# A two-layer attention kernel: GpSimd's subtractions wait for x and the k diagonals, ScalarE scales and rounds x, the q tiles stand between the film chunks, and the warm-up is longer

## The chip, the cores and the metric

The kernel runs on all 8 NeuronCores of one Trainium2 chip, one batch element on each, with no exchange between them. The metric is the device time of the slowest core, in microseconds (us). The cores stand in two dies of four.

## The reference, cut to what matters

Per batch element x is 512 rows of 512 columns. Two conditioned attention layers follow each other. Each is:

```python
xn = layernorm(x) * scale + bias
q, k, v = xn @ Wq + bq, xn @ Wk + bk, xn @ Wv + bv   # masked rows: k far down, v zero
q = softmax(q over the columns of a head); k = softmax(k over the 512 rows)
att = k^T v per head;  y = q att                     # 16 heads in layer 0, 8 in layer 1
scale, shift = split(silu(emb) @ W_emb + b_emb)      # W_emb: 1024 x 1024, "film"
h = silu(layernorm(y) * (1 + scale) + shift) @ W_out + b_out
x = x + h
```

All of it is float32. The kernel keeps the precision by splitting each operand of a product into a rounded high part and a low part, which is the rest (value minus high part), and adding three products.

## The kernel before, in words

x is worked on in 4 tiles of 128 rows. A product of one tile with one weight matrix is 12 matmuls of 128 by 512: high x by high weight, high x by low weight, low x by high weight, over 4 chunks each (`product`, L365). For the first product of all, the low weights come last.

**Who makes the parts.** ScalarE (ACT) rounds the weights (`high_weights`, L943), scales the turned x (`scale_x`, L955), scales v by its mask (`mask_v`, L968) and takes the exponentials of k (`exp_k`) and of q (`exp_q`, L984). GpSimd (POOL) makes the low weights (`low_weights`, L1093), the reciprocal roots of the variances (`x_factor` L1075, `y_factor` L1080), and adds the output bias to x (`bias_residual`, L1112). VectorE (DVE) has the moments (L598 to L602) and the normalising (`normalise_x`, L606), in layer 0 the rounding of turned x (L612, L616) and two pieces of the first k weights (L631, L638), the low part of x (L623), the running maximum of k (`raise_k_max`), the diagonals that shift k (`make_k_shift`, L693 to L705), half of the film product (`weight_film`, L762 and L767, 8 chunks), and the maximum and shift of q (`take_q`, L715 and L717).

**The order.** Every engine runs a list written out by hand. Each instruction waits on counting semaphores and blocks all that is behind it on its engine. TensorE (PE) in layer 0: transposes of x tile 0, a few warm-up matmuls on zeros, k of the four tiles with the transposes of the next x tile between (`between`, at the third matmul), v of tile 0, transpose of the k maximum, v of tile 1, `shift_k` (L431, waits for the diagonals), v of tile 2, v of tile 3, the film parts (L507), `attention` (L482), then q of the tiles with their transposes (L371) and the `attend` products. Layer 1 differs only in small swaps. `attention` waits for `v_ready` of all four tiles, so for ACT's `mask_v(layer, 3)`.

**Where ACT puts the output weights.** In both layers ACT's list is: `exp_k` of four tiles, `mask_v(layer, 2)`, the four `high_weights(layer, O, c)`, and only then `mask_v(layer, 3)`. In layer 0 the eight roundings of layer 1's k and v weights follow, and then `exp_q(0, 0)`.

**The loads.** All loads go out on one queue, SyncE's (SP), in the order of `RAW_PARTS`, into 5 slots of 1 MB. A load into a used slot waits until the last user of the load five places before it is done. The output weights of layer 0 take the slot of Wq of layer 0, those of layer 1 (`in_L_cond_W_out`) the slot of Wq of layer 1, so these two lines decide when they go out:

```python
else:
    sp.wait_ge(w_low_ready[part_before], CHUNKS * (layer_before + 1))
```

Here `part_before` is Q in both cases: each output-weight load is issued when POOL has done its fourth low part of that layer's q weights.

## Time and profile before

| what | value |
|---|---|
| median of 3 runs | 160.01 us (158.65 to 161.03) |
| the profiled execution, its own time | 157.62 us |
| its span (slowest core, core 1) | 155.8 us |
| spans of the 8 cores | 152.0 to 155.8 us |
| busy: PE, DVE, POOL, ACT | 135.8, 105.7, 80.3, 73.3 us |
| DMA: bytes, mean rate | 19.79 MB, 127 GB/s |

A row of a timeline has: start us, busy us, engine, line, operation, output and inputs, shapes, count of merged instructions, and in brackets how long the engine stood idle before it and what ended that. A busy time of several merged instructions is their total. A row of the chain of waits has start, length, engine, tile, line. "SPq" is SyncE issuing a load.

### The profile page before, as it was taken

What the parts mean: (1) busy time and instruction counts of PE and PEld (TensorE: products, weight loads), DVE (VectorE), ACT (ScalarE), POOL (GpSimd) and SP (SyncE); (2) the same over time, 40 slices, a digit from 0 to 9 for tenths busy, and PEclk for the clock granted to TensorE, in tenths of its full rate; (3) what the DMA queues carried; (4) which work ended last, traced back from release to release, by engine and by line L of the source; (5) the groups of instructions that cost most, each with busy time, mean ns of one, the idle gap of its engine ahead of it and who ended that gap; (6) DMA issues with size and microseconds to landing.
All of it is one profiled execution on the core that took longest, in us unless ns stands there. A gap on an engine that the chain in (4) does not pass through costs nothing.

```text
span 155.8 us, 2359 instructions; the slowest of 8 cores (152.0 to 155.8 us)
## 1 busy us (share of the span) xinstructions
PE 135.8 (87%) x861; PEld 108.4 (70%) x861; DVE 105.7 (68%) x210; ACT 73.3 (47%) x148; POOL 80.3 (52%) x95
## 2 busy tenths in 40 slices
PE   7467999996969939989699999985999999897893
PEld 7355788685628738788477888664868778885692
DVE  0659957344999983689979864479516638699812
ACT  3142279536375171286396559504370122465640
POOL 4443298999999999101454233993074001014250
PEclk9955699899999999999999999997799999999999
DMA  4898998999879939990000000035000000000123
GB/s 106 154 282 172 355 141 104 299 395 321 290 189 233 329 99 347 313 355 38 0 0 0 4 0 0 0 58 216 0 0 2 4 0 0 0 0 0 67 72 135
DMA packets 10819, 19.79 MB, mean 127 GB/s; under 512 B 1076, under 2 KB 1460, under 8 KB 10808
## 3 DMA queue, kind: packets, MB, share of 16 engines
q1 hardware_dynamic: 10808, 19.64, 43.6%
q8 instruction: 7, 0.11, 0.3%
q14 instruction: 4, 0.03, 0.1%
HBM read 18.59 MB, written 1.05 MB: 126 GB/s over the span
## 4 chain that ended last, share of the span: by engine, by line
PE 41%; DVE 21%; DMA 13%; SPq 10%; ACT 7%; issue 3%; POOL 2%; DVEq 0%
PE psum_w L365 20%; DMA raw_weights<-in_L_cond_film_emb_W 13%; PE psum_k L365 8%; DVE film_shift_rows L762 6%; PE psum_t L371 4%; PE psum_k L495 3%; ACT turned L995 3%; DVE normed L830 2%; SPq L294 2%; DVE normed L813 2%; SPq L309 2%; POOL turned_low L1087 2%; PE psum_w L456 2%; SPq L302 1%; SPq L305 1%
## 5 line engine op out<-in xcount | busy, mean ns | idle before, releaser
L1080 POOL TENSOR_TENSOR y_rstd<-y_var,minus_half 128x1 f32<-128x1 f32 x8 | 4.5, 561 | 36.7 <-DVE y_var L826 36.7
L955 ACT ACTIVATE turned<-psum_t,params 128x128 f32<-128x128 f32 x32 | 12.1, 459 | 11.8 <-PE psum_t L371 11.8
L762 DVE SCALAR_TENSOR_TENSOR film_shift_rows<-raw_weights,emb_cols,film_shift_rows 128x512 f32<-128x512 f32 x14 | 16.7, 1191 | 0.6
L995 ACT ACTIVATE turned<-psum_t,film_shift,film_scale 128x128 f32<-128x128 f32 x32 | 12.1, 463 | 8.2 <-PE psum_t L371 8.1
L1093 POOL TENSOR_TENSOR w_low_o<-raw_weights,w_high_o 128x512 fp32r<-128x512 f32 x8 | 11.0, 1400 | 7.3 <-ACT w_high_o L943 7.3
L1075 POOL TENSOR_TENSOR x_rstd<-x_var,minus_half 128x1 f32<-128x1 f32 x8 | 5.6, 695 | 16.0 <-DVE x_var L602 16.0
L1093 POOL TENSOR_TENSOR w_low_q<-raw_weights,w_high_q 128x512 fp32r<-128x512 f32 x8 | 10.4, 1327 | 5.0 <-ACT w_high_q L943 5.0
L984 ACT ACTIVATE q<-q 128x512 f32<-128x512 f32 x8 | 5.1, 632 | 16.7 <-DVE q L717 16.7
L365 PE MATMUL psum_k<-w_high_k,turned_high 128*128 128x512 f32 x32 | 10.8, 437 | 1.9 <-DVE turned_high L612 1.9
L968 ACT ACTIVATE v<-psum_w,v_mask 128x512 f32<-128x512 f32 x8 | 5.5, 692 | 13.1 <-PE psum_w L365 13.1
L715 DVE TENSOR_REDUCE q_max<-psum_w 128x16 f32<-128x512 f32 (+1 forms) x8 | 5.5, 687 | 9.0 <-PE psum_w L456 9.0
L1112 POOL TENSOR_TENSOR x_rows<-x_rows,bias_o 128x512 f32<-128x512 f32 x8 | 11.4, 1452 | 0.1
L371 PE MATMUL psum_t<-ident,normed 128*128 128x128 f32 x60 | 9.8, 288 | 1.6 <-DVE normed L830 1.3
L371 PEld LDWEIGHTS psum_t<-ident,normed 128*128 128x128 f32 x60 | 7.1, 146 | 4.7 <-DVE normed L830 3.0
L1093 POOL TENSOR_TENSOR w_low_v<-raw_weights,w_high_v 128x512 fp32r<-128x512 f32 x8 | 10.3, 1312 | 0.1
L365 PE MATMUL psum_w<-w_high_v,turned_high 128*128 128x512 f32 x32 | 9.9, 433 | 0.0
L1093 POOL TENSOR_TENSOR w_low_k<-raw_weights,w_high_k 128x512 fp32r<-128x512 f32 x7 | 9.7, 1405 | 0.4 <-DVE w_high_k L631 0.4
L365 PE MATMUL psum_w<-w_high_o,turned_high 128*128 128x512 f32 (+1 forms) x32 | 8.3, 383 | 1.6 <-ACT turned_high L1001 1.2
L1087 POOL TENSOR_TENSOR turned_low<-turned,turned_high 128x512 fp32r<-128x512 f32 x6 | 7.6, 1273 | 3.7 <-ACT turned_high L1001 3.7
L365 PE MATMUL psum_k<-w_high_k,turned_low 128*128 128x512 f32 x32 | 9.3, 417 | 0.0
L495 PE MATMUL psum_k<-att,qT 128*128 128x132 f32 x64 | 9.1, 286 | 0.0
L606 DVE TENSOR_SCALAR normed<-x_rows,x_moments,x_rstd 128x512 f32<-128x512 f32 x8 | 7.2, 902 | 2.8 <-POOL x_rstd L1075 2.6
(135 smaller groups left out, 337.7 us busy)
## 6 DMA issues: line engine op xcount, KB each, us to landing
raw_weights<-in_L_cond_film_emb_W SPq DMA_DIRECT2D x4, 1024.0 KB, 18.9
raw_weights<-in_L_cond_W_emb SPq DMA_DIRECT2D x4, 1024.0 KB, 9.8
raw_weights<-in_L_cond_Wv SPq DMA_DIRECT2D x2, 1024.0 KB, 9.7
raw_weights<-in_L_cond_Wq SPq DMA_DIRECT2D x2, 1024.0 KB, 12.8
x_rows<-in_x SPq DMA_DIRECT2D x4, 256.0 KB, 7.0
raw_weights<-in_L_cond_Wk SPq DMA_DIRECT2D x4, 256.0 KB, 7.3
raw_weights<-in_L_cond_film_out_W SPq DMA_DIRECT2D x1, 1024.0 KB, 7.9
raw_weights<-in_L_cond_Wk SPq DMA_DIRECT2D x1, 1024.0 KB, 7.0
```

What stands on the lines that cost most here:

```text
L365: mm = pe.matmul(bank[:, columns], lhs[:, t, c, :], pairs, start=(c == 0 and n == 0), stop=(m != Q and c == CHUNKS - 1 and n == 2))
L371: mm = pe.transpose(psum_t[:, bank, c, :], tile[:, t, c * P:(c + 1) * P], ident[:, :])
L495: mm = pe.matmul(y_bank(t)[:, g, 0:BCOLS], qT[:, t, g, :], att_of[layer][:, g, :], start=True, stop=True)
L606: dve.tensor_scalar(normed[:, t, :], x_rows[:, t, :], x_moments[:, t, 0:1], x_rstd[:, t:t + 1], ALU.subtract, ALU.mult).then_inc(xn_ready, 1)
L715: dve.tensor_reduce(q_max[:, t, 0:heads], by_head, AX_X, ALU.max).then_inc(q_max_done, 1)
L762: dve.scalar_tensor_tensor(out=film_shift_rows[:, :], in0=weights, scalar=scale, in1=film_shift_rows[:, :], op0=ALU.mult, op1=ALU.add)\
L955: act.activation(turned[:, t, c, :], first_xT(c) if first else psum_t[:, t % 2, c, :], ACT.Identity, scale=params[:, layer, LN_SCALE + c:L ...
L995: act.activation(turned[:, t, c, :], psum_t[:, t % 2, c, :], ACT.Silu, scale=film_scale[:, layer, c:c + 1], bias=film_shift[:, layer, c:c ...
L1075: pool.tensor_tensor(x_rstd[:, t:t + 1], x_var[:, t:t + 1], minus_half[:, :], ALU.pow)\
L1087: pool.tensor_tensor(low, full, high, ALU.subtract).then_inc(g_low_ready[1], 1)
L1093: pool.tensor_tensor(w_low[m][:, c, :], slot[:, c, :], w_high[m][:, c, :], ALU.subtract)\
L1112: pool.tensor_tensor(x_rows[:, t, :], x_rows[:, t, :], bias_o[:, layer, :], ALU.add)\
```

## The change

**Warm-up.** 19 zero matmuls instead of 11 at the start, 8 instead of 4 after the first transposes, and 3 new ones before the fourth matmul of the first product.

**DVE, start of layer 0.** The roundings of whole x tiles 1 to 3 and of the third chunk of the first k weights leave DVE. Its list of the remaining operations is reordered: two casts of x tile 0 come before the moments of tile 1, the other two right after them; the fourth k chunk's rounding and subtraction come after the moments of tile 2 and the normalising of tile 2.

**ACT, start of layer 0.** It takes what left DVE. `scale_x(0, 0)` comes before the second k chunk, which waits for its load, instead of after it.

**POOL.** `low_weights(0, K, (0,))` waits for x tile 0 normalised, `low_weights(0, K, (1, 2))` for tile 1. Of the low q weights of layer 0 chunks 1 to 3 wait for the k diagonals; in layer 1 all four do.

**DVE, both layers.** `take_q(layer, 0)` and `take_q(layer, 1)` come before the last and between the last two film chunks, instead of after both.

```diff
-WARM_UP = (11, 4)
+WARM_UP = (19, 8, 3)
...
-                    project_k(0, 0, (EARLY, lambda: turn_x(0, 1)))
+                    project_k(0, 0, {EARLY: lambda: turn_x(0, 1), CHUNKS - 1: lambda: warm_up(WARM_UP[2])})
...
-            def high_of_x(t):
-                dve.wait_ge(xT_scaled, CHUNKS * nth(0, t))
-                dve.tensor_copy(turned_high[:, t, :, :], turned[:, t, :, :]).then_inc(x_high_ready, 1)
...
                     normalise_x(0, 0)
+                    high_of_first_x(range(CHUNKS // 2))
                     x_moments_of(0, 1)
-                    high_first_k(2)
-                    high_of_first_x(range(CHUNKS // 2))
+                    high_of_first_x(range(CHUNKS // 2, CHUNKS))
                     normalise_x(0, 1)
-                    high_of_first_x(range(CHUNKS // 2, CHUNKS))
-                    high_first_k(3)
                     low_of_x(0, 0)
                     x_moments_of(0, 2)
+                    high_first_k(3)
+                    normalise_x(0, 2)
                     low_first_k(3)
-                    high_of_x(1)
-                    normalise_x(0, 2)
                     low_of_x(0, 1)
                     x_moments_of(0, 3)
                     make_masks()
-                    high_of_x(2)
...
-                weight_film(layer, range(EMB_CHUNKS - 2, EMB_CHUNKS))
+                take_q(layer, 0)
                 add_film(layer)
-                take_q(layer, 0)
+                weight_film(layer, (EMB_CHUNKS - 2,))
                 take_q(layer, 1)
+                weight_film(layer, (EMB_CHUNKS - 1,))
                 take_q(layer, 2)
...
                     high_weights(0, K, 0)
+                    scale_x(0, 0)
                     high_weights(0, K, 1)
-                    scale_x(0, 0)
+                    high_weights(0, K, 2)
                     scale_x(0, 1)
+                    high_of_x(0, 1)
                     scale_x(0, 2)
+                    high_of_x(0, 2)
                     high_weights(0, V, 0)
+                    scale_x(0, 3)
+                    high_of_x(0, 3)
                     high_weights(0, V, 1)
-                    scale_x(0, 3)
...
             x_factor(0, 0)
+            pool.wait_ge(xn_ready, 1)
             low_weights(0, K, (0,))
             x_factor(0, 1)
+            pool.wait_ge(xn_ready, 2)
             low_weights(0, K, (1, 2))
             x_factor(0, 2)
...
-            low_weights(0, Q)
+            low_weights(0, Q, (0,))
+            pool.wait_ge(k_diagonals_ready, 1)
+            low_weights(0, Q, range(1, CHUNKS))
             low_of_bias_q()
...
                     spread_masks(layer)
+                    pool.wait_ge(k_diagonals_ready, layer + 1)
                     low_weights(layer, Q)
```

## Rows read from the trace of the kernel before

**Rows 1.** Span and mean granted TensorE clock of two cores.

```profile
core 1: 155.8 us, clock 0.951
core 4: 153.5 us, clock 0.989
```

**Rows 2.** The chain of waits, core 1, around layer 1's k shift.

```profile
102.24 0.70 DVE k_top L693
...
104.06 1.20 DVE k_top L698
...
105.29 1.73 DVE k_shift_diagonals L705
...
107.06 1.90 PE psum_k L431 x4
```

**Rows 3.** Timeline of layer 1, core 1: low q weights, output-weight load, its rounding, attention.

```profile
96.08 5.45 POOL L1093 TENSOR_TENSOR w_low_q<-raw_weights,w_high_q 128x512 fp32r<-128x512 f32 x4 [4.96 <-ACT w_high_q L943]
...
101.56 0.37 SPq L294 DMA_DIRECT2D raw_weights<-in_L_cond_W_out  x1
...
113.09 2.17 ACT L943 CAST w_high_o<-raw_weights 128x512 fp32r<-128x512 f32 x4
...
115.98 2.09 PE L482 MATMUL psum_k<-v,k_exp 128*64 128x66 f32 x64
```

**Rows 4.** SyncE's own waits, core 1, 90 to 120 us: total, times, longest.

```profile
SPq L294 <- POOL w_low_q L1093: 38.9, 1, 38.9
```

**Rows 5.** Loads: count, size, us from issue to landing, slowest core.

```profile
raw_weights<-in_L_cond_W_out SPq DMA_DIRECT2D x1, 1024.0 KB, 6.8
```

**Rows 6.** The same load on core 0.

```profile
raw_weights<-in_L_cond_W_out SPq DMA_DIRECT2D x1, 1024.0 KB, 5.0
```

**Rows 7.** Timeline of core 4: k-maximum reduce and attention of layer 1.

```profile
101.59 0.69 DVE L693 TENSOR_REDUCE k_top<-psum_t 128x4 f32<-128x512 f32 x1 [0.83 <-PE psum_t L422]
...
113.62 2.09 PE L482 MATMUL psum_k<-v,k_exp 128*64 128x66 f32 x64
```

**Rows 8.** Timeline, core 1: a small two-input operation with POOL idle.

```profile
67.97 0.16 DVE L794 TENSOR_TENSOR film_scale<-film_sums,params 128x4 f32<-128x4 f32 x1
```

**Rows 9.** Timeline of layer 0, core 1, from the k maximum to the first q transpose.

```profile
32.69 0.69 DVE L693 TENSOR_REDUCE k_top<-psum_t 128x4 f32<-128x512 f32 x1 [2.60 <-PE psum_t L422]
...
35.95 0.37 SPq L294 DMA_DIRECT2D raw_weights<-in_L_cond_film_out_W  x1
35.98 0.69 DVE L705 TENSOR_TENSOR k_shift_diagonals<-ident_pairs,k_top 128x512 fp32r<-128x512 f32 x1
...
39.23 6.39 POOL L1112 TENSOR_TENSOR x_rows<-x_rows,bias_o 128x512 f32<-128x512 f32 x4
...
43.83 2.18 ACT L943 CAST w_high_o<-raw_weights 128x512 fp32r<-128x512 f32 x4 [2.66 <-DMA raw_weights<-in_L_cond_film_out_W]
...
51.74 3.28 DVE L762 SCALAR_TENSOR_TENSOR film_shift_rows<-raw_weights,emb_cols,film_shift_rows 128x512 f32<-128x512 f32 x2
...
54.05 2.18 ACT L943 CAST w_high_v<-raw_weights 128x512 fp32r<-128x512 f32 x4 [3.36 <-DMA raw_weights<-in_L_cond_Wv]
...
57.15 0.66 PE L371 MATMUL psum_t<-ident,q 128*128 128x128 f32 x4 [2.36 <-ACT q L984]
```

**Rows 10.** Timeline of the start, core 1: moments of tile 1, normalising of tile 2, warm-up.

```profile
1.05 4.53 PE L530 MATMUL psum_k<-q 128*128 128x128 f32 x22 [1.05 <-DVE q L850]
...
8.88 0.69 DVE L598 BATCH_NORM_STATS2 x_stats<-x_rows 128x6 f32<-128x512 f32 x1 [1.08 <-DMA x_rows<-in_x]
...
17.13 0.55 DVE L606 TENSOR_SCALAR normed<-x_rows,x_moments,x_rstd 128x512 f32<-128x512 f32 x1
```

**Rows 11.** Timeline of core 4: normalising of tile 0, k-maximum reduce of layer 0.

```profile
7.94 1.48 DVE L606 TENSOR_SCALAR normed<-x_rows,x_moments,x_rstd 128x512 f32<-128x512 f32 x1 [0.75 <-POOL x_rstd L1075]
...
31.86 0.69 DVE L693 TENSOR_REDUCE k_top<-psum_t 128x4 f32<-128x512 f32 x1 [2.43 <-PE psum_t L422]
```

**Rows 12.** Core 1 in stretches: busy time of each engine, then the granted clock, DMA share and rate.

```profile
108.00:112.00 4.00, 4.00 (x14) 3.29 (x13) 3.19 (x5) 2.15 (x4) 0.00 (x0) 0.66 0.02 4
```

More of the change, by code:

```diff
@@ L357, in product @@
                     for c in range(CHUNKS):
-                        if between and n * CHUNKS + c == between[0]:
-                            between[1]()
+                        if between and n * CHUNKS + c in between:
+                            between[n * CHUNKS + c]()
                         if n == 0 and first_high:
@@ L538, in _ @@
                     warm_up(WARM_UP[1])
-                    project_k(0, 0, (EARLY, lambda: turn_x(0, 1)))
-                    project_k(0, 1, (EARLY, lambda: turn_x(0, 2)))
-                    project_k(0, 2, (EARLY, lambda: turn_x(0, 3)))
+                    project_k(0, 0, {EARLY: lambda: turn_x(0, 1), CHUNKS - 1: lambda: warm_up(WARM_UP[2])})
+                    project_k(0, 1, {EARLY: lambda: turn_x(0, 2)})
+                    project_k(0, 2, {EARLY: lambda: turn_x(0, 3)})
                     pe.wait_ge(mask_most_ready, 1)
@@ L551, in _ @@
                 else:
-                    project_k(layer, 0, (EARLY, lambda: turn_x(layer, 1)))
-                    project_v(layer, 0, (EARLY, lambda: turn_x(layer, 2)))
-                    project_k(layer, 1, (EARLY, lambda: turn_x(layer, 3)))
+                    project_k(layer, 0, {EARLY: lambda: turn_x(layer, 1)})
+                    project_v(layer, 0, {EARLY: lambda: turn_x(layer, 2)})
+                    project_k(layer, 1, {EARLY: lambda: turn_x(layer, 3)})
                     project_k(layer, 2)
@@ L581, in _ @@
                 attend(layer, 3)
-                project_out(layer, 0, (MIDDLE, lambda: turn_y(layer, 1)))
-                project_out(layer, 1, (MIDDLE, lambda: turn_y(layer, 2)))
+                project_out(layer, 0, {MIDDLE: lambda: turn_y(layer, 1)})
+                project_out(layer, 1, {MIDDLE: lambda: turn_y(layer, 2)})
                 turn_y(layer, 3)
@@ L874, in _ @@
                     raise_k_max(0, 0)
-                    high_of_x(3)
                     low_of_x(0, 3)
```

## The prediction

> **What bounds the kernel now.** I read the chain of waits first. Most of it is TensorE (PE), with two stretches in which PE stands because VectorE (DVE) is late. In layer 1 the k shift is one of them: two reads of a 128 by 4 table and one 128 by 512 product take from 102.24 to 107.01 us [rows 2], although a small operation with GpSimd (POOL) idle takes 0.16 us [rows 8] and the product 0.69 us at 35.98 [rows 9]. In that time POOL subtracts or adds without pause [rows 3]. So far the change aims at the right place.
>
> Then I read who waits for the operation that is moved. POOL's low q weights are not only an operand of PE: SyncE's queue stands 38.9 us for them [rows 4], and issues the load of layer 1's output weights at 101.56, right behind the fourth, which ends at 101.53 [rows 3]. That load takes 6.8 us on core 1 and 5.0 us on core 0 [rows 5, 6]. It lands at 108.4, and ScalarE (ACT) rounds it only from 113.09 [rows 3], so there are 4.7 us of slack. Attention starts 2.9 us after this rounding begins (115.98 less 113.09), because the mask of v tile 3 stands behind the four roundings in ACT's list.
>
> In layer 0 the same load has no slack: ACT stands 2.66 us for it until 43.83 [rows 9]. There PE stands again at the first q transpose, at 57.15, until ACT has taken the exponential.
>
> **The change, part by part.**
>
> *Layer 1, POOL waits for the diagonals.* The tables shrink to 0.16 us, one each 0.2: the reduce ends at 102.93, the two tables at 103.04 and 103.24, the product runs from 103.44 to 104.13 instead of ending at 107.01. PE is free from its v product at about 104.8 (12 matmuls from 101.96), so the shift starts there and not at 107.06 [rows 2]: 2.3 us sooner. But POOL starts its four subtractions at 104.2 instead of 96.08. DVE's film chunks now run beside them. Four POOL operations of this shape beside film chunks took 6.39 us at 39.23 [rows 9], the four q ones mostly without took 5.45 [rows 3]. I take 6.4, as film chunks start right after the diagonals. SyncE then issues the load at 110.6, it lands after 6.8 at 117.4, and attention starts 2.9 later, at 120.3. Before it was 115.98: 4.3 us later on core 1. On core 4 the reduce is at 101.59 and attention at 113.62 [rows 7]; the same steps (1.9, 6.4, 6.8, 2.9) give 119.6, 6.0 later. The 4.7 us of slack are what hid the load until now. Bounds: 5.45 and 5.0 us instead of 6.4 and 6.8 make it 2.8 less; nothing speaks for more than 1 us over.
>
> The Trainium skill (SBUF — State Buffer, section "Who interferes with whom") says that the engine that comes second for the shared port is blocked for the whole operation of the first. By that rule one film chunk of 0.8 and one subtraction of 1.3 would make pairs of 2.1 and four of them 8.4 us, and attention would come 2 us later still. The row has 6.39, so the row is used.
>
> The Trainium skill (DMA: Bandwidth & Descriptors, section "Anatomy of one DMA — SWDGE (gpsimd) path") puts a transfer at about 2.0 us plus its bytes at 436 GB/s, 4.4 us for this load. By it attention would be 2.4 us sooner on core 1. The traces have 5.0 to 6.8, so this too is left to the rows.
>
> *The clock.* In 108 to 112 us the granted clock of core 1 is 0.66 of the upper level of 2.4 GHz [rows 12], after PE stood 2.3 us for the shift. Reduce to attention takes 13.74 us on core 1 and 12.03 on core 4 [rows 3, 7]: the lower level costs 1.7 us. With the change PE has nothing left from about 112 (film part done) until 120.3, over 8 us, so I take 1.7 us on every core, behind attention. Bounds 0 and 3.4 (twice). The sums: core 1 +6.0, core 4 +7.7.
>
> *Layer 0, three of four subtractions wait.* Reduce at 32.69, the same 0.5 us pause behind it, then tables and product alone: diagonals at 35.0 instead of 36.67, 1.7 us sooner. POOL's last q subtraction ends at 38.8 (three of 1.24, the film quarter lands only at 38.64 here) instead of 35.92, and the output-weight load is issued 2.9 us later than 35.95. On cores where film work is there at once it is 4 us. Part of that the queue hides, as the load stands behind a film quarter. Attention, 2.9 us after 43.83, comes 0 to 2.9 us later. PE then needs 8.0 us to the first q transpose, 54.7 to 57.6, against 57.15 today [rows 9].
>
> *`take_q` ahead of two film chunks.* This takes 3.28 us at 51.74 [rows 9] from DVE's way to the first q tile. What is late next is ACT: it rounds v weights from 54.05, when they land, to 56.23, and only then comes the exponential, so the transpose starts at 56.95 at best. Gain 0.2 us. Together layer 0's middle gives -0.2 to +0.5; I take 0 on core 1 and +0.5 on core 4. In layer 1 PE does not stand at this transpose: nothing.
>
> *The start.* Tile 0's normalising shrinks from 1.48 to 0.55 us [rows 10, 11]. On core 1 tile 1's moments wait for their load at 8.88 either way; its normalised tile is there at 11.2 (1.1 for moments and variance, 0.6 factor, 0.55). Then POOL does two subtractions (1.36 each, from rows 3), with a DVE operation of 0.7 ahead and a cast of 0.4 between, and only then tile 2's factor: that tile's normalising starts at 15.5 instead of 17.13 [rows 10]. The fourth piece of the low k weights comes behind it now, so of the 1.6 us I keep 1.1 to the k maximum of layer 0. On core 4 tile 0 is late (7.94). The two casts wait for POOL's subtraction, so tile 1's moments cannot start before 7.94 + 0.55 + 1.4 + 0.4, 10.3: 1.4 later than on core 1, and the k maximum at 33.0 instead of 31.86 [rows 11]: +1.1. Bounds -1.6 and +1.5. ACT's new casts have its idle time as cover.
>
> *Warm-up.* 11 matmuls take 4.53 us [rows 10]; 8 more end at 7.3 to 8.8 us, which is where the first transposes come. At worst 0.5 us, covered by the load of tile 1 at 8.88; it may hold the upper clock level. I take 0, with -0.5 to +0.5.
>
> **Sum.** Core 1: 155.8 - 1.1 + 0 + 6.0 = 160.7. Core 4: 153.5 + 1.1 + 0.5 + 7.7 = 162.8 [rows 1], and that one is now the slowest: 7.0 over 155.8. On the profiled execution's 157.62 us this makes 164.6, on the median of 160.01 it makes 167.0. The profiled execution lies 2.4 below the median, as some clock losses are in the median that the change makes general. I forecast 166.
>
> **The rivals.** A difference of 2% (3.2 us: 156.8 to 163.2) is about what a measurement of this kernel can tell from none.
>
> - *Forecast: the output-weight load, issued late, holds attention in layer 1.* For: rows 3 and 4, and ACT's list. Against: nothing in the trace. 166 (163.2 to 169), chance 0.60.
> - *Layer 0's load is not hidden either.* Place: attention of layer 0. It decides once the load lands over 3 us later, so that PE's 8.0 us to the transpose end last. Film work beside the subtractions (1.1 more) and a loss of clock (1.7) add 3 us, and core 4's start may add 1: 170. Chance 0.15.
> - *The same load, at its lower bounds.* 5.45 and 5.0, no clock loss: core 4 has +3.2 in layer 1 instead of 7.7, 153.5 + 1.1 + 0.5 + 3.2 = 158.3; with the median's 4.2 over the span, 162.5. Chance 0.13, within 2%.
> - *Faster: the load is not what attention waits for.* That needs it to be on chip by 109, against 110.6 for its issue alone. Then the freed port counts in full: core 1 -1.1 - 1.7 - 2.3 - 1.7 = 149.0, core 4 153.5 + 1.1 - 1.7 - 2.2 = 150.7, so 155. It decides from an issue before 103. Chance 0.06.
> - *The change does not do what it says:* the small operations are long for another reason than POOL. Then the shift stays at 107.06 and POOL waits for 107.01: the load is 2.9 us later again, 168. Chance 0.06.
>
> So faster 0.06, within 2% 0.13, slower 0.81. The range 161 to 171 takes in the slower cases and the lower bounds; it leaves out the faster case and some 0.1 at the ends.
>
> **What would show it.** In the changed profile: SyncE's issue of layer 1's output weights 8 to 10 us behind the k-maximum reduce (before 0.7 us ahead of it); ACT idle before `w_high_o` on that load in layer 1, by 4 us or more; PE idle before attention by some 8 us; a granted clock under 1 behind it; the tables at 0.16 us each. In layer 0 the first q transpose within 1 us of its old distance to the k maximum, with ACT's v roundings ending last. I am wrong if that load lands before ACT has masked v tile 2, or if POOL's order lets the fourth subtraction end by 105.

## The result, and the profile after

The changed kernel takes 165.95 us at the median (4 runs), against 159.33 us for the kernel before in the same comparison (4 runs). The ratio is 1.0435, with a 95% interval of 1.0368 to 1.0502: slower by 6.9 us. One disturbed execution (177.39 us) is left out of the ratio. The profiled execution took 165.88 us, on a span of 164.1. The slowest core is core 3, not core 4 as the sum had it (compare [rows 1]):

```profile
core 1: 157.8 us, clock 0.967
...
core 3: 164.1 us, clock 0.948
core 4: 159.0 us, clock 0.967
```

The chain of waits of core 3, in order of time (start us, us, what), has a stretch without a releaser ahead of attention in both layers. "issue" is TensorE (PE) standing in front of the matmul that follows:

```profile
43.48 6.29 issue
49.77 2.04 PE psum_k L482 x128
51.81 4.51 PE psum_w L365 x12
57.32 2.59 PE psum_w L365 x12
...
114.92 7.05 issue
121.97 3.79 PE psum_k L482 x64
125.76 3.38 PE psum_w L365 x12
130.14 2.59 PE psum_w L365 x12
```

In both layers the work right behind the stretch runs long: attention takes 2.04 us in layer 0 and 3.79 in layer 1, against 1.29 and 2.09 on every core before, and the twelve q matmuls behind it 4.51 and 3.38 us, the next twelve 2.59.

What PE waits for is in the timeline of layer 1, here of core 1 (start, busy, engine, line, operation, idle time before and its end):

```profile
100.26 0.17 DVE L692 TENSOR_TENSOR k_top<-k_top,params 128x4 f32<-128x4 f32 x1
100.65 0.69 DVE L701 TENSOR_TENSOR k_shift_diagonals<-ident_pairs,k_top 128x512 fp32r<-128x512 f32 x1
101.42 6.50 POOL L1090 TENSOR_TENSOR w_low_q<-raw_weights,w_high_q 128x512 fp32r<-128x512 f32 x4 [13.08 <-DVE k_shift_diagonals L701]
107.95 0.37 SPq L294 DMA_DIRECT2D raw_weights<-in_L_cond_W_out  x1
113.33 2.18 ACT L936 CAST w_high_o<-raw_weights 128x512 fp32r<-128x512 f32 x4 [7.13 <-DMA raw_weights<-in_L_cond_W_out]
115.41 0.68 ACT L961 ACTIVATE v<-psum_w,v_mask 128x512 f32<-128x512 f32 x1
116.19 3.79 PE L482 MATMUL psum_k<-v,k_exp 128*64 128x66 f32 x64 [7.13 <-issue]
```

Against [rows 2, 3]: the tables are short, the diagonals start 1.2 us behind the k-maximum reduce (99.46) instead of 3.05. But GpSimd's (POOL) four subtractions start only there, SyncE (SP) issues the load behind the fourth, and ScalarE (ACT) stands 7.13 us for it. The mask of the last v tile, and so attention, comes behind.

The clock in the stretches of that core (us busy and instructions of PE, its weight loads, VectorE (DVE), ACT and POOL, then granted clock, DMA share, GB/s) is 1.00 until PE stops, then it falls. 0.50 is the lower of its two levels, 1.2 GHz:

```profile
108.00:112.00 4.00, 1.06 (x9) 0.15 (x8) 2.72 (x3) 0.00 (x0) 4.00 (x3) 1.00 0.68 206
112.00:116.00 4.00, 0.00 (x0) 0.00 (x0) 0.00 (x0) 2.67 (x5) 3.69 (x4) 0.67 0.15 56
116.00:120.00 4.00, 3.81 (x65) 3.72 (x65) 0.00 (x0) 0.09 (x1) 2.96 (x3) 0.50 0.02 4
```

Layer 0 is the surprise. Core 3 there:

```profile
33.88 0.69 DVE L701 TENSOR_TENSOR k_shift_diagonals<-ident_pairs,k_top 128x512 fp32r<-128x512 f32 x1
34.66 4.83 POOL L1090 TENSOR_TENSOR w_low_q<-raw_weights,w_high_q 128x512 fp32r<-128x512 f32 x3 [2.25 <-DVE k_shift_diagonals L701]
39.51 0.37 SPq L294 DMA_DIRECT2D raw_weights<-in_L_cond_film_out_W  x1
39.93 0.50 SPq L294 DMA_DIRECT2D raw_weights<-in_L_cond_Wk  x1
46.91 2.18 ACT L936 CAST w_high_o<-raw_weights 128x512 fp32r<-128x512 f32 x4 [7.48 <-DMA raw_weights<-in_L_cond_film_out_W]
60.25 0.66 PE L371 MATMUL psum_t<-ident,q 128*128 128x128 f32 x4
```

The load goes out 6.8 us behind the reduce (32.70), 3.1 before. Layer 1's k weights go out 0.4 us behind it, where before there were 5.6 us between the two (41.50 and, in [rows 9], 35.95, on core 1). The load is used 7.4 us after its issue. And the first q transpose has no idle time ahead of it any more: PE now gets there last, where before it stood 2.36 us [rows 9].

Cutting each core's time at the same events gives the table of the stages (medians over the 8 cores, us, from the timelines of the profiled executions; a median of differences need not be the difference of medians):

| stage | before | after |
|---|---|---|
| moments of x tile 0 to k-maximum reduce, layer 0 | 26.3 | 25.5 |
| reduce to attention, layer 0 | 12.6 | 15.9 |
| attention to first q transpose, layer 0 | 10.8 | 10.5 |
| q transpose to reduce, layer 1 | 45.1 | 45.1 |
| reduce to attention, layer 1 | 12.8 | 16.7 |
| attention to first q transpose, layer 1 | 8.8 | 10.6 |
| from there to the end of the span | 31.1 | 31.1 |

### The profile page after: what moved, and what is told of

Same layout as the page of the kernel before. It is cut to its first block, busy times and chain, and to the rows that moved or that the text cites. A ratio compares the mean times of both kernels' runs of the same rounds, so it can differ in the third digit from the quotient of the medians.

```text
span 164.1 us, 2422 instructions; the slowest of 8 cores (157.8 to 164.1 us)
## 1 busy us (share of the span) xinstructions
PE 138.9 (85%) x891; PEld 112.6 (69%) x891; DVE 101.1 (62%) x206; ACT 75.3 (46%) x152; POOL 81.0 (49%) x95
## 4 chain that ended last, share of the span: by engine, by line
PE 54%; POOL 12%; issue 11%; DVE 10%; ACT 6%; DMA 4%; POOLq 0%
PE psum_w L365 31%; PE psum_k L365 7%; DMA x_rows<-in_x 4%; PE psum_t L371 4%; PE psum_k L482 4%; POOL w_low_v L1090 3%; PE psum_k L495 3%; ACT turned L988 3%; POOL w_low_k L1090 3%; PE psum_t L507 2%; DVE normed L826 2%; POOL x_rstd L1072 2%; PE psum_w L456 2%; DVE normed L809 2%; POOL turned_low L1084 2%
## 5 line engine op out<-in xcount | busy, mean ns | idle before, releaser
L758 DVE SCALAR_TENSOR_TENSOR film_shift_rows<-raw_weights,emb_cols,film_shift_rows 128x512 f32<-128x512 f32 x14 | 20.7, 1480 | 0.5
L1090 POOL TENSOR_TENSOR w_low_q<-raw_weights,w_high_q 128x512 fp32r<-128x512 f32 x8 | 12.6, 1601 | 15.3 <-DVE k_shift_diagonals L701 15.3
L948 ACT ACTIVATE turned<-psum_t,params 128x128 f32<-128x128 f32 x32 | 12.1, 456 | 11.9 <-PE psum_t L371 10.4
L482 PE MATMUL psum_k<-v,k_exp 128*32 128x34 f32 (+1 forms) x192 | 5.8, 272 | 13.3 <-issue 13.3
L482 PEld LDWEIGHTS psum_k<-v,k_exp 128*32 128x32 f32 (+1 forms) x192 | 5.6, 183 | 15.1 <-issue 15.1
L988 ACT ACTIVATE turned<-psum_t,film_shift,film_scale 128x128 f32<-128x128 f32 x32 | 12.1, 459 | 8.2 <-PE psum_t L371 8.1
L1090 POOL TENSOR_TENSOR w_low_v<-raw_weights,w_high_v 128x512 fp32r<-128x512 f32 x8 | 11.3, 1446 | 0.1
L1109 POOL TENSOR_TENSOR x_rows<-x_rows,bias_o 128x512 f32<-128x512 f32 x8 | 11.1, 1413 | 0.1
L936 ACT CAST w_high_o<-raw_weights 128x512 fp32r<-128x512 f32 x8 | 4.4, 614 | 14.5 <-DMA raw_weights<-in_L_cond_film_out_W 7.5
L365 PE MATMUL psum_k<-w_high_k,turned_high 128*128 128x512 f32 x32 | 10.5, 421 | 0.3 <-DVE w_high_k L627 0.2
L530 PE MATMUL psum_k<-q 128*128 128x128 f32 x60 | 9.8, 334 | 1.0 <-DVE q L846 1.0
L365 PE MATMUL psum_w<-w_high_q,turned_high 128*128 128x512 f32 x32 | 10.5, 456 | 0.0
L530 PEld LDWEIGHTS psum_k<-q 128*128 128x128 f32 x60 | 9.4, 246 | 1.1 <-DVE q L846 1.0
L1090 POOL TENSOR_TENSOR w_low_o<-raw_weights,w_high_o 128x512 fp32r<-128x512 f32 x8 | 9.9, 1264 | 0.2 <-ACT w_high_o L936 0.2
## 6 DMA issues: line engine op xcount, KB each, us to landing
raw_weights<-in_L_cond_Wk SPq DMA_DIRECT2D x1, 1024.0 KB, 10.3
```

The costliest lines, as they stand in the source:

```text
L365: mm = pe.matmul(bank[:, columns], lhs[:, t, c, :], pairs, start=(c == 0 and n == 0), stop=(m != Q and c == CHUNKS - 1 and n == 2))
L482: mm = pe.matmul(att_psum(layer)[of_head, g, :], k_exp[:, t, at:at + width], v_of(layer)[:, t, g * (P // width) + h, :], start=(t == 0), s ...
L530: pe.matmul(psum_k[:, TILES - 1, 0:P], idle, idle, start=True, stop=True)
L758: dve.scalar_tensor_tensor(out=film_shift_rows[:, :], in0=weights, scalar=scale, in1=film_shift_rows[:, :], op0=ALU.mult, op1=ALU.add)\
L948: act.activation(turned[:, t, c, :], first_xT(c) if first else psum_t[:, t % 2, c, :], ACT.Identity, scale=params[:, layer, LN_SCALE + c:L ...
L988: act.activation(turned[:, t, c, :], psum_t[:, t % 2, c, :], ACT.Silu, scale=film_scale[:, layer, c:c + 1], bias=film_shift[:, layer, c:c ...
```

## The experiments

All are edits of the changed kernel unless said otherwise, and all ratios are to the kernel before, run beside it on the same chip. "The wait" is GpSimd's wait for the diagonals. The stage figures are medians over the cores, as above.

### Taking out the wait of layer 1

```diff
                     spread_masks(layer)
-                    pool.wait_ge(k_diagonals_ready, layer + 1)
                     low_weights(layer, Q)
```

> The changed kernel without GpSimd's wait for the diagonals in layer 1 alone. Theory A (the wait delays the load of layer 1's output weights and that load holds attention): the load is issued within 1 us of the k-maximum reduce again, the distance from the reduce to attention falls from a median of 16.7 us over the cores to 12 to 13.7 (the tables are long again), and from attention to the end it falls from 39.7 to 37.9 on cores that keep the clock. That is 4 to 5.7 us off 166, so 160 to 162, about 161, with layer 0 unchanged (15.9 us from reduce to attention). Theory B (something else in the change holds attention in layer 1, the reordered film chunks for instance): the distance stays at 15 us or more, and the time at 164 to 166.

Measured: 159.55 us, ratio 1.0003 (0.9952 to 1.0055). Timeline of core 4 in layer 1:

```profile
102.65 0.37 SPq L294 DMA_DIRECT2D raw_weights<-in_L_cond_W_out  x1
103.36 0.69 DVE L689 TENSOR_REDUCE k_top<-psum_t 128x4 f32<-128x512 f32 x1 [0.83 <-PE psum_t L422]
104.16 0.95 DVE L692 TENSOR_TENSOR k_top<-k_top,params 128x4 f32<-128x4 f32 x1
106.37 1.72 DVE L701 TENSOR_TENSOR k_shift_diagonals<-ident_pairs,k_top 128x512 fp32r<-128x512 f32 x1
114.14 2.16 ACT L936 CAST w_high_o<-raw_weights 128x512 fp32r<-128x512 f32 x4
```

The tables are long again, the load goes out 0.7 us ahead of the reduce, and ACT does not stand for it (no bracket). Reduce to attention is 13.7 us at the median, attention to the first q transpose 8.80. This one wait is worth 1.0435 less 1.0003, 4.3% or 6.9 us: as much as the whole loss. Theory A holds. The time is just under its range, though layer 0 has 17.0 us from reduce to attention in this profile.

### Taking out the wait of layer 0

```diff
-            low_weights(0, Q, (0,))
-            pool.wait_ge(k_diagonals_ready, 1)
-            low_weights(0, Q, range(1, CHUNKS))
+            low_weights(0, Q)
```

> The changed kernel without GpSimd's wait in layer 0 alone. In layer 0 the distance from the k-maximum reduce to attention grew from a median of 12.6 to 15.9 us, and that to the first q transpose from 23.7 to 26.5. Theory A (the late issue of the output-weight load by that wait): reduce to attention goes back to 12 to 13.5, reduce to q transpose to 23.5 to 24.5, and the time falls by 2 to 3 us, to about 163.5. Theory B (two 1 MB loads that are now issued within 1 us of each other share the bandwidth, because TensorE comes to the film part sooner in any case, or the new order of film chunks): reduce to attention stays above 14.5 and the time falls by under 1 us, 165 to 166.

Measured: 164.58 us, ratio 1.0335 (1.0258 to 1.0411). Core 1, layer 0:

```profile
34.92 0.37 SPq L294 DMA_DIRECT2D raw_weights<-in_L_cond_film_out_W  x1
40.27 0.37 SPq L294 DMA_DIRECT2D raw_weights<-in_L_cond_Wk  x1
41.50 2.18 ACT L936 CAST w_high_o<-raw_weights 128x512 fp32r<-128x512 f32 x4 [1.56 <-DMA raw_weights<-in_L_cond_film_out_W]
```

Reduce to attention is back at 12.55 us. So the lateness of layer 0 is this wait's, as theory A has it. In the time it gives back 1.0%, 1.6 us, under the 2 to 3 expected, and the intervals of 1.0335 and 1.0435 overlap, so this size is loose. The span is that of one core, and here core 4 has 13.5 us from attention to the first q transpose where the median is 10.5.

### Both waits put into the kernel before

```diff
-            low_weights(0, Q)
+            low_weights(0, Q, (0,))
+            pool.wait_ge(k_diagonals_ready, 1)
+            low_weights(0, Q, range(1, CHUNKS))
...
+                    pool.wait_ge(k_diagonals_ready, layer + 1)
                     low_weights(layer, Q)
```

> The kernel before with the two waits of GpSimd and nothing else of the change. Theory A (the waits are the whole loss, and the rest of the change gives back about 1 us): 167 to 168, reduce to attention 15.5 to 16 us in layer 0 and 16.7 in layer 1. Theory B (the rest of the change has part of the loss, in layer 0 above all): 162 to 165, with under 14.5 us from reduce to attention in layer 0.

Measured: 167.14 us, ratio 1.0468 (1.0364 to 1.0571), with 15.8 us from reduce to attention in layer 0 and 16.7 in layer 1. The waits alone make as large a loss as the whole change (1.0435), so nothing else in it is needed to explain the loss.

### The rest of the change alone

With both of the edits above that take a wait out:

> The changed kernel without either of GpSimd's waits: the kernel before with the new start, the longer warm-up and the q tiles between film chunks alone. Theory A (the start gives 0.8 us, as x tile 0's moments to the k-maximum reduce take 25.5 instead of 26.3 us at the median, and the moved q tiles 0.2, since ScalarE's v roundings are next): 0.5 to 1.2 us below the kernel before, ratio 0.993 to 0.997. Theory B (the freed start is lost again at the first q transpose, which hangs on landings): ratio 0.997 to 1.003. Theory C (the moved q tiles are worth their full 3.3 us of film chunks): ratio 0.98 or under.

Measured without the waits (start, warm-up and q tiles are left): 160.15 us, ratio 0.9927 (0.988 to 0.9974). With the q tiles put back as well:

```diff
+                weight_film(layer, range(EMB_CHUNKS - 2, EMB_CHUNKS))
-                take_q(layer, 0)
                 add_film(layer)
-                weight_film(layer, (EMB_CHUNKS - 2,))
+                take_q(layer, 0)
                 take_q(layer, 1)
-                weight_film(layer, (EMB_CHUNKS - 1,))
                 take_q(layer, 2)
```

> a_no_waits with the q tiles put back behind the last two film chunks, so only the start and the warm-up of the change are left. Its distance to a_no_waits is the worth of the moved q tiles: 0 to 0.4 us by theory A (ScalarE's roundings of layer 1's v weights end last at that transpose), 2 us or more by theory C (VectorE's film chunks do). Against the kernel before: 0.3 to 1 us less.

Measured: 160.74 us, ratio 1.0053 (1.0009 to 1.0097). Of these two only the times are used. The moved q tiles are worth 1.26%, 2.0 us, and the two intervals do not overlap: neither 0.2 (A) nor 3.3 (C). The new start with its warm-up is worth nothing, and by its interval costs 0.1 to 1.0%. Theory A names the right total (0.5 to 1.2 us gained) with the wrong parts. Where the 2.0 us of the q tiles come from was not found out. Against a_no_wait1 (1.0003) the 0.9927 prices layer 0's wait once more, at 0.8%, again with overlapping intervals.

### Attention taken out from behind the load

The wait only costs because ACT's list puts attention's last input behind the load. This moves that input, in both layers, and keeps both waits:

```diff
                 mask_v(layer, 2)
+                mask_v(layer, 3)
                 for c in range(CHUNKS):
                     high_weights(layer, O, c)
-                mask_v(layer, 3)
```

> The changed kernel with ScalarE's mask of v tile 3 ahead of the four roundings of the output weights in both layers, so attention does not stand behind that load; both of GpSimd's waits stay. Theory A (the load holds attention by ScalarE's order alone): attention in layer 1 starts 9 to 10 us behind the reduce instead of 16.7 and TensorE keeps its clock there; what stands next is the exponential of the first q tile, behind the load (17.5 us from the reduce with its four roundings: 13.9 plus 2.2 plus the rest), which TensorE reaches at about the same time, so 5 to 8 us are gained in layer 1 and 0 to 2 in layer 0: 158 to 161, about 159. Theory B (attention is held by something else, as GpSimd's subtractions or the freed port): the time stays within 2 us of 166.

Measured: 155.81 us, ratio 0.9711 (0.9595 to 0.9826). Core 1, layer 1, where the reduce is at 99.79:

```profile
108.27 0.37 SPq L294 DMA_DIRECT2D raw_weights<-in_L_cond_W_out  x1
109.31 2.09 PE L482 MATMUL psum_k<-v,k_exp 128*64 128x66 f32 x64
113.52 2.18 ACT L936 CAST w_high_o<-raw_weights 128x512 fp32r<-128x512 f32 x4 [4.41 <-DMA raw_weights<-in_L_cond_W_out]
```

The load is as late as before this edit, yet attention starts 9.5 us behind the reduce, without idle time, at the full clock (2.09 us). Theory A holds and B falls: the same two waits that cost 7 us are in a kernel that is 10 us faster than the changed one. In layer 0 attention comes 10.6 us behind the reduce on every core, but the first q transpose only 13.0 behind attention. On core 0 the exponential that it needs stands behind ACT's roundings of layer 1's v weights:

```profile
53.09 2.18 ACT L936 CAST w_high_v<-raw_weights 128x512 fp32r<-128x512 f32 x4 [1.28 <-DMA raw_weights<-in_L_cond_Wv]
55.17 0.63 ACT L977 ACTIVATE q<-q 128x512 f32<-128x512 f32 x1
55.85 0.66 PE L371 MATMUL psum_t<-ident,q 128*128 128x128 f32 x4 [0.84 <-ACT q L977]
```

### The freed port by itself

a_mask_first with both waits taken out, so that only the time of the small operations differs.

> The changed kernel with v tile 3 masked ahead of the output-weight roundings (as a_mask_first) and with both of GpSimd's waits taken out. It prices the freed port itself, now that attention does not stand behind the load. Theory A (the waits' own gain is what the trace shows, tables 0.16 instead of 1.2 us and the k shift sooner): reduce to attention is longer than in a_mask_first by 1.5 to 2.5 us in layer 1 (11 to 12 instead of 9.5), and the lower clock comes back behind the idle stretch; in layer 0 attention is 1 us later but the first q transpose up to 2 us sooner, since the loads come sooner. Sum 1 to 3 us slower than a_mask_first's 155.8: about 157.5. Theory B (TensorE has other work or the next wait takes the gain): within 0.7 us of 155.8.

Measured: 156.87 us, ratio 0.9844 (0.9789 to 0.99). Reduce to attention in layer 1 goes from 9.5 back to 13.7 us (12.03 on the cores that keep the clock). In layer 0 attention comes 1.7 us later and the q transpose 1.2 us sooner (22.4 instead of 23.6 behind the reduce). So with the wait of layer 1 attention comes sooner, as it was made for, by 2.5 us and 1.7 more of clock. That is theory A's account of the stages. In the total 1 us is left beside layer 0's opposite sign, and the intervals of 0.9711 and 0.9844 overlap, so the times do not settle between A and B.

### Are the two loads in each other's way?

```diff
             for n in range(1, len(RAW_PARTS)):
+                if RAW_PARTS[n] == ("weights", 1, K):
+                    _, landed, times = raw_slot("weights", 0, O)
+                    sp.wait_ge(landed, times)
                 load_raw(n)
```

> The changed kernel, with SyncE issuing layer 1's k weights only when layer 0's output weights have landed. It tests whether the two 1 MB loads, issued 0.7 to 1.3 us apart in the changed kernel and 5.5 us apart before, slow each other. Theory A (they share the bandwidth): the output weights land 5.2 to 5.6 us after their issue on every core instead of 5.4 to 8.4 (median 6.8), attention of layer 0 comes 1 to 2 us sooner on those cores, and the time is 0.5 to 2 us below 166, about 164.7. Theory B (the long landings are of another origin, the other cores' loads or film quarters still under way): landing still 5.4 to 8 us, time within 0.5 us of 166, or later by 1 us through the later k and v weights.

Measured: 166.88 us, ratio 1.0457 (1.04 to 1.0515). Core 2, layer 0:

```profile
37.75 0.37 SPq L294 DMA_DIRECT2D raw_weights<-in_L_cond_film_out_W  x1
43.61 0.37 SPq L294 DMA_DIRECT2D raw_weights<-in_L_cond_Wk  x1
43.62 2.18 ACT L939 CAST w_high_o<-raw_weights 128x512 fp32r<-128x512 f32 x4 [5.94 <-DMA raw_weights<-in_L_cond_film_out_W]
50.72 2.18 ACT L939 CAST w_high_k<-raw_weights 128x512 fp32r<-128x512 f32 x4 [4.34 <-DMA raw_weights<-in_L_cond_Wk]
56.18 2.18 ACT L939 CAST w_high_v<-raw_weights 128x512 fp32r<-128x512 f32 x4 [3.28 <-DMA raw_weights<-in_L_cond_Wv]
```

From issue to use is 5.3 to 6.2 us (median 5.5) instead of 5.4 to 8.4 (6.8): the two loads do share, 1.3 us at the median of these two profiles. Attention comes 1.2 us sooner. But on core 2 and three others the k and v weights are then so late that the first q transpose takes 12 to 13.7 us from attention. The time does not fall. So theory A is right on the landing and wrong on the time. Sharing is the smaller part of the loss in layer 0 (before, issue to use was 6.4); the later issue is the larger.

Theory B has a part as well: the 1 MB of film weights issued ahead can still be under way. The longest landing of this load in these runs has that beside it, on core 7 of the last kernel below (m_old_warm_up):

```profile
32.98 0.51 SPq L294 DMA_DIRECT2D raw_weights<-in_L_cond_film_out_W  x1
38.53 0.37 SPq L294 DMA_DIRECT2D raw_weights<-in_L_cond_Wk  x1
45.62 2.18 ACT L936 CAST w_high_o<-raw_weights 128x512 fp32r<-128x512 f32 x4 [3.63 <-DMA raw_weights<-in_L_cond_film_out_W]
```

The load takes 12.6 us though the next one goes out 5.6 us behind it. The film weights issued at 27.70 land only at 42.7. On the five cores of that kernel where they land within 3 us of the load's issue it takes 5.9 to 7.2 us.

### The clock behind the idle stretch

28 unused matmuls for PE in layer 1, ahead of attention:

```diff
                 pe.wait_ge(k_exp_ready, nth(layer, TILES - 1))
+                if layer:
+                    warm_up(28)
                 pe.wait_ge(v_ready, nth(layer, TILES - 1))
```

> The changed kernel with 28 idle matmuls of TensorE (128 by 128, results unused) between the last film part and attention in layer 1, put behind the exponentials of k. They fill about 6 of the 7 us that TensorE stands there. Theory A (the idle stretch costs clock behind it): attention takes 2.09 us again instead of up to 3.79 and from attention to the first q transpose 8.8 instead of 10.6 us, so 1.8 us less: 164.2. Theory B (the clock is lost for another reason or comes back by itself as soon): the 10.6 stays, and the time within 0.5 us of 166, or 1 us later if the fillers outlast the load.

Measured: 165.08 us, ratio 1.0346 (1.0275 to 1.0416). Stretches of core 1, where attention starts at 121.83 and ends in 2.09 us (columns as above):

```profile
116.00:120.00 4.00, 4.00 (x39) 4.00 (x38) 0.52 (x1) 0.99 (x2) 3.79 (x4) 1.00 0.57 218
120.00:124.00 4.00, 3.43 (x77) 3.17 (x76) 0.04 (x1) 1.78 (x4) 4.00 (x4) 1.00 0.02 4
```

The clock stays at 1.00. From attention to the first q transpose the seven cores whose load was there in time have 8.80 us (10.4 on core 3), as before the change, and reduce to attention is unchanged at 16.7. Theory A: the idle stretch costs 1.8 us of clock in the trace. In the time it is 0.9%, 1.4 us, but the two intervals overlap, so the times alone do not show it.

### A version that beats both

The two steps that the last timelines ask for: the v roundings of layer 1 behind the exponential of q tile 0, and no wait in layer 0, where the early load is worth more than the short tables. The lines that take this wait out are those of a_no_wait0 above; the others are:

```diff
                 mask_v(layer, 2)
+                mask_v(layer, 3)
                 for c in range(CHUNKS):
                     high_weights(layer, O, c)
-                mask_v(layer, 3)
                 if layer == 0:
-                    for m in (K, V):
-                        for c in range(CHUNKS):
-                            high_weights(1, m, c)
+                    for c in range(CHUNKS):
+                        high_weights(1, K, c)
                 exp_q(layer, 0)
+                if layer == 0:
+                    for c in range(CHUNKS):
+                        high_weights(1, V, c)
                 exp_q(layer, 1)
```

> a_mask_first without the wait in layer 0, and with ScalarE's roundings of layer 1's v weights behind the exponential of q tile 0 instead of ahead of it. Theory A (layer 0's first q transpose now stands behind these roundings, 2.2 us, and behind the load they wait for): reduce to the first q transpose in layer 0 falls from 23.7 us to 19 to 21, which with the clock that TensorE keeps makes 2 to 4 us less than a_mask_first: about 152.8. Theory B (TensorE stands there behind something else: the transposes of the film rows, which wait for VectorE): under 1 us, 155 to 156.

Measured: 150.91 us, ratio 0.9462 (0.9391 to 0.9533). Core 1, layer 0:

```profile
50.01 0.63 ACT L977 ACTIVATE q<-q 128x512 f32<-128x512 f32 x1 [1.21 <-DVE q L713]
51.70 2.18 ACT L936 CAST w_high_v<-raw_weights 128x512 fp32r<-128x512 f32 x4 [1.07 <-DMA raw_weights<-in_L_cond_Wv]
51.76 0.66 PE L371 MATMUL psum_t<-ident,q 128*128 128x128 f32 x4
```

Attention to the q transpose is 8.0 us, the 8.0 that PE needs for its own work, and six of the eight cores keep the full clock throughout. Reduce to transpose is 20.4 us at the median, as theory A has it. The gain over a_mask_first is 4.9 us by the medians, above its 2 to 4, and 2.5% or 4.0 us by the ratios (0.9711 less 0.9462), at their upper end.

Next, the same with the wait of layer 0 kept, and both sets of roundings moved further back (only the lines added are shown):

```diff
                 exp_q(layer, 0)
+                if layer == 0:
+                    for c in range(CHUNKS):
+                        high_weights(1, K, c)
                 exp_q(layer, 1)
                 copy_q(layer, 0)
+                if layer == 0:
+                    for c in range(CHUNKS):
+                        high_weights(1, V, c)
```

> a_mask_first with both waits, and with ScalarE's roundings of layer 1's k weights behind the exponential of q tile 0, those of v behind the first copy of a transposed q. Against m_v_behind it has the layer-0 wait back. Theory A (with both orders of ScalarE changed the layer-0 wait gains what it takes from the tables, attention 10.6 instead of 12.3 us behind the reduce, and the q transpose follows 8 us behind attention on most cores): up to 1.7 us under m_v_behind, 149.5 to 150.5. Theory B (the later load of the output weights, still ahead of the exponential, or VectorE's film chunks hold the q transpose): 8 to 12 us from attention to it, 151 to 154.

Measured: 153.34 us, ratio 0.9535 (0.943 to 0.964). Attention comes at 10.6 us as expected, the transpose 12.1 us behind it, so theory B has the time and, but for 0.1 us, the distance. The intervals of this kernel and the one above overlap. Of its two causes the load is not what ends last: on all eight cores ScalarE has rounded the output weights and stands 0.9 to 7.8 us for q tile 0 from VectorE. Core 1:

```profile
43.73 2.18 ACT L936 CAST w_high_o<-raw_weights 128x512 fp32r<-128x512 f32 x4 [2.88 <-DMA raw_weights<-in_L_cond_film_out_W]
52.77 0.63 ACT L977 ACTIVATE q<-q 128x512 f32<-128x512 f32 x1 [6.86 <-DVE q L713]
53.45 0.66 PE L371 MATMUL psum_t<-ident,q 128*128 128x128 f32 x4 [1.69 <-ACT q L977]
```

On cores 1, 3 and 4 VectorE comes to q tile 0 late, as its film chunks are late, which fits the other cause in theory B. On the others the exponential starts 17.3 to 18.5 us behind the reduce and the transpose comes at 20.8 to 22.9; what holds PE there was not found out.

Last, the fastest kernel so far with the warm-up of the kernel before:

```diff
-WARM_UP = (19, 8, 3)
+WARM_UP = (11, 4)
...
-                    project_k(0, 0, {EARLY: lambda: turn_x(0, 1), CHUNKS - 1: lambda: warm_up(WARM_UP[2])})
+                    project_k(0, 0, {EARLY: lambda: turn_x(0, 1)})
```

> m_v_behind (150.9 us, its layer stages alike on nearly all cores) with the warm-up of the kernel before: 11 and 4 idle matmuls instead of 19, 8 and 3. Theory A (the warm-up is worth nothing, 0 with 0.5 to either side): x tile 0's moments to the k-maximum reduce stay within 0.5 us of 25.5, time 150.4 to 151.5. Theory B (it is what holds the upper clock in the first projections): that distance grows by 1 us or more and the granted clock in the first 15 us is lower: 152 or more.

Measured: 150.13 us, ratio 0.9339 (0.9283 to 0.9395), the fastest of all. Core 1 from 10 to 15 us, with the long warm-up and, second, with the old one:

```profile
10.00:15.00 5.00, 3.62 (x21) 2.76 (x20) 3.15 (x11) 3.05 (x7) 3.80 (x4) 1.00 0.97 337
```

```profile
10.00:15.00 5.00, 3.65 (x10) 2.41 (x10) 3.07 (x10) 2.92 (x7) 3.92 (x4) 0.50 0.95 203
```

The long warm-up does hold the upper level (1.00 instead of 0.50), and it does not pay: the stage from x tile 0's moments to the reduce takes 25.5 instead of 26.0 us, and the time is no shorter (the intervals of 0.9462 and 0.9339 just overlap). So theory A on the worth, with theory B's clock.

## Why the prediction was right, and where it was not

**The direction and the cause: shown.** The prediction was 166.0 and 161 to 171, slower; measured are 165.95 us and a ratio of 1.0435. Its cause, the output-weight load issued late behind POOL's four subtractions in layer 1, carries 6.9 us by the run without that wait.

**The steps of layer 1.** On core 1: the diagonals 1.2 us behind the reduce (1.2 predicted), the four subtractions 6.50 us (6.4), the issue 8.5 us behind the reduce (8 to 10), rounding to attention 2.9 us (2.9). The term that was mis-sized is the landing: 6.8 us was taken from core 1, 5.4 was measured (5.0 to 6.2 over the cores), near the 5.0 of [rows 6]. So attention came 16.7 us behind the reduce, not 18.1, and the term is +3.0 on core 1 and +4.6 on core 4 instead of +4.3 and +6.0. The clock term is right: 1.8 us against 1.7, and the filler shows that the idle stretch makes it. By the exclusive lock of the Trainium skill (SBUF — State Buffer, section "Who interferes with whom") the four subtractions were to take an estimated 8.4 us; the trace does not agree, with 6.50. By the Trainium skill (DMA: Bandwidth & Descriptors, section "Anatomy of one DMA — SWDGE (gpsimd) path") the load was to land in an estimated 4.4 us. That fit is stated for DMAs that GpSimd issues, and this one is SyncE's; the shortest time from issue to use on the eight cores is 5.0, so the trace lies between the estimate and the 6.8 that was taken.

**The middle of layer 0: the step that failed.** The prediction gave it -0.2 to +0.5 us. On the two cores it worked on that came out (-0.2 on core 1, +0.2 on core 4, from the reduce to the first q transpose), but on the others it is +1.4 to +4.6, with +4.6 on the slowest. That the two came out is partly luck. They are the cores on which the load was already used latest before (11.1 and 11.0 us behind the reduce, 8.8 to 10.0 on the others), and in this one profile the load then lands fast on them: 5.4 and 5.6 us from issue to use, after 7.9 and 7.6. The layer 0 of a_no_wait1 and a_filler1 is the same program, and there core 1 takes 28.2 and 27.8 us from reduce to transpose and core 4 26.4 and 25.2, against 24.5 and 24.7 before.

Two terms were too small. Attention was to come 0 to 2.9 us later, with "part of that the queue hides": it comes 3.3 us later at the median and up to 4.4, from an issue 2.5 us later and a landing 0.4 us longer at the median. And PE was to need 8.0 us from there to the transpose: it takes 9.6 to 12.6. On core 3 that is 10.5, and the lines above show why: attention 2.04 instead of 1.29 and the first q product 4.51 instead of 2.59, 2.7 us at the lower clock behind an idle stretch, a loss that the forecast counted only in layer 1. This is the rival "layer 0's load is not hidden either", at the place that it named. It was given 0.15. Its time, 170, was too high, as its 4 us for layer 0 stood on top of a layer-1 term and a start term that were too large; in the runs the wait of layer 0 costs some 1.6 us (0.8 to 1.0%, with overlapping intervals).

**The start and the warm-up.** Predicted -1.1 us on core 1 and +1.1 on core 4, which made core 4 the slowest. Measured from the moments of tile 0 to the reduce: 25.5 us on both, from 28.2 and 25.8. The first step for core 4 holds: tile 1's moments were to come 4.2 us behind tile 0's (10.3 less 6.1) and come 4.0, from 3.2 before. That this would reach the k maximum is wrong: core 3 has tile 0 at 7.19 us, also with 4.0 to the next moments, and still needs 25.5 to the reduce. In the time the start is worth nothing (1.0053). The warm-up was predicted at 0 with 0.5 to either side and may hold the clock. It holds it (1.00 against 0.50 in 10 to 15 us), and is worth nothing that the runs show.

**`take_q`.** Predicted 0.2 us, measured 2.0. The 0.2 came from one core, where the v roundings end last.

**So the total fits better than its parts.** Core 4 was to end at 162.8 and ended at 159.0; core 3 ended at 164.1. By its stages core 3 has +1.5 (tile 0 later), +4.6 (middle of layer 0), +3.0 (layer 1's attention) and +2.3 (its clock), 11.4 together; the span grew by 10.7. A loss in layer 0 that the forecast left out took the place of a layer-1 term and a start term that were too large, and 1.5 us came from an x tile that was late on that core in this execution. That 166.0 fits 165.95 so closely is luck; the direction and the cause are not.

**The three other rivals** fell: the tables did shrink to 0.16 us once POOL was held back, so the change does what it says; the load is what attention waited for; and the lower bounds would have needed no loss of clock.

## What to carry to other kernels

A wait put on one engine to free a port is paid by all that follows on that engine's list, and by each queue that waits for it: here a 1 MB load. What makes that dear is a third list, which puts an unrelated input of the critical product behind the load. Moving that one instruction is worth more (some 10 us, 165.95 to 155.81) than either having or not having the waits. Only behind it does the wait of layer 1 bring attention forward (9.5 us behind the reduce instead of 12.0 to 13.7); that the time falls with it, 155.81 against 156.87, is within the intervals. Work out such a sum on every core, and not on two of them: a landing time differs from core to core and from one execution to the next.

## What the runs showed of the hardware

- A 4-column table operation of VectorE takes 0.16 to 0.17 us with GpSimd idle and 0.95 to 1.20 beside GpSimd's subtractions, the 128 by 512 product 0.69 and 1.72.
- Subtractions of GpSimd and film operations of VectorE, run against each other, take 1.63 us (6.50 for 4) and 1.68 us (8.38 for 5) each, where alone they take 1.27 (before, core 1, at 99.01) and 0.75 (before, core 1, at 107.44). So both slow down, but less than by the sum of the two, 2.02, which a pair would take if each waited for all of the other.
- The 1 MB load of output weights was used 5.0 to 6.2 us after its issue in layer 1 of the changed kernel, and 5.2 to 9.7 us after it in layer 0, over the cores of four kernels with the same layer-0 waits (after, a_no_wait1, a_filler1, b_waits). Holding back the next load narrowed this to 5.3 to 6.2. In b_waits it took 6.9 to 8.3 us on the four cores where the next load went out 0.4 us behind it, and 5.2 to 5.5 on those with 0.8 to 1.0 us. In m_old_warm_up, with 5.4 to 5.6 us between the two, it landed in 5.9 to 12.6 us, longest where the film weights ahead of it landed last. Whether these two explain the whole spread is open.
- PE idle for 7 us came back at the lower clock (0.50), and attention of layer 1 then took up to 3.79 us instead of 2.09. With idle matmuls in the gap it took 2.09 on seven cores, and 2.81 on core 3, whose load was late.
